# A Mamba-2 layer with LoRA FFN on eight cores: y of a half finished within one slot, output pair 3 in the next group's slot 1, opening written out

## The chip, the cores and the metric

The kernel runs on all eight cores of one Trainium2 chip. Each core computes 128 of the 2 x 512 tokens and shares nothing with the others. The time is the device time of the slowest core, in microseconds (us). The cores' spans lie between 504.2 and 509.5 us before the change.

## The reference, cut to what matters

```
h     = x * rsqrt(mean(x^2) + eps) * norm_w
proj  = h @ in_proj_w.T                     # gate 8192 | hidden 8192, B 1024, C 1024 | dt 128
hBC   = silu(causal_conv(proj[hidden, B, C], 4 taps))
dt    = softplus(dt + dt_bias); A_cs = cumsum(-exp(A_log) * dt)   # per head
y     = SSD scan of hidden, B, C over chunks of 128 tokens, with decays exp(A_cs_i - A_cs_j), + Dp * hidden
yg    = y * silu(gate)
y     = yg * rsqrt(mean over each of 8 groups of yg^2 + eps) * gnorm_w
x1    = layernorm(x + x + y @ out_proj_w.T)
out   = layernorm(x1 + x1 @ (kernel + lora_B.T lora_A terms) + bias)
```

There are 128 heads of 64 channels in 8 groups; the heads of a group share B and C.

## The kernel before

Work runs over 8 groups (g) of 10 **slots** (t); n = 10 g + t numbers the slot and its **tile** of 128 projected channels. Tile 0 of a group is B (bT), tile 1 is C for the core's own 128 tokens only (cT, the short tile), tiles 2 to 9 are the eight hidden tiles, numbered k = 0 to 63 over all groups. A **half** a of a group is four hidden tiles: halves 2g and 2g + 1.

Each of the five engines has its own program, written out by hand in order, and meets the others only through semaphores. An instruction that waits holds all behind it on its engine. In a slot n:

- SyncE (L257 to L359) loads: load_tile(n + 5), the gate weights, the decays of the next group (load_decay, two broadcasts of cs_scr), load_growth, and the output weights in pairs (load_out, two buffers).
- ScalarE (L606 to L778): split_tile(n + 2) rounds the weights to wch; conv_silu(n - 1); conv_last(n), the first tap of the convolution, read from PSUM bank (n + 1) % 2. Beside them stand split_out (woh of an output pair), gate_silu, magnitude and decay (abs and exp of the decays, in slots 7 and 8), y_hi and squares.
- VectorE (L780 to L1045): take_hidden of the tile before the last (hin), conv_rest(n) (three taps), and by slot the chain of y: take_own, take_past (slot 8 for half 2g, slot 2 of the next group for 2g + 1), add_parts, apply_gate (a slot later), then y_hi and squares on ScalarE, then y_lo and reduce_squares.
- GpSimd (L1047 to L1144): tile_lo and out_lo (rests of the weights), skip_part (dT), difference.
- TensorE (L361 to L604): turn_hidden (transposes of a tile once conv_silu is through), form_past, form_own, gate_tile, project(n), and after it project_out of an output pair in slots 3, 5, 7 and 9 of the next group. project and project_out multiply in three steps (high by high, high by low, low by high: L364 to L366). cross(g) in slot 3 multiplies C and B.

project(n) waits for the convolution of tile n - 2, since both use the same PSUM bank:

```
                elif m > 2:
                    pe.wait_ge(taps, m - 2)
```

form_past(k) waits for take_hidden(k); turn_hidden(k) for conv_silu of its tile; project_out for y_lo (ylo) and out_lo (wo_lo):

```
                pe.wait_ge(hev, k + 1)
                pe.wait_ge(silu, n + 1)
                pe.wait_ge(ylo, 2 * g + p // 2 + 1)
```

On VectorE the steps of slots 0 and 1 are, in order: y_lo(2(g - 1)), conv_rest of tile 0; take_hidden of the last tile, reduce_squares, conv_rest of tile 1.

The opening normalises x, transposes it, projects dt (project(-1)), and computes dt's softplus by a polynomial of ten steps on VectorE (L917 to L928), the sums pcs (L939) and their exps; from them come the decays (cs_scr, ecs_scr through DRAM, pdtd, tmq through TensorE: turn_decays, turn_inputs). lora_factor and lora_product form the LoRA part of the FFN's weights in bank 7, and take_product adds it to weff (ffn_w). After slot 79 come the last two output steps, two layernorms and the FFN.

Of the kernel before, what the change touches and what calls it, by code (L numbers as in the profile page):

```python
# [114 lines left out]
def build(nc, x, live, lora_gate, norm_w, w_tiles, w_c, w_gate, conv_tab, dt_bias, a_log, w_out,  # L115
          ffn_w, ffn_b, lora_a, lora_b, lora_as, lora_bs, ident, causal, rank_sel, cs_scr, ecs_scr, out):
    with ExitStack() as ctx:
# [70 lines left out]
        pe_, pp, prelu, pdt = (gy[:, i * SEQ:(i + 1) * SEQ] for i in range(4))  # L188
# [69 lines left out]
        def _(sp):  # L258
# [30 lines left out]
            def load_decay(g, h):  # L289
                need(sp, owd, 2 * (g - 2) + h + 1 if g > 1 else 0)  # L290
                lo = g * HPG + h * HH
                src = cs_scr[lo:lo + HH, :].rearrange("h t -> (h t)").unsqueeze(0)
                sp.dma_start(heads(g, h), src.to_broadcast([P, HH * P])).then_inc(ld_dec[h], 16)
# [26 lines left out]
            load_tile(6)  # L320
            sp.wait_ge(s_cs, NC)
# [6 lines left out]
            for g in range(NG):  # L328
                for t in range(NT):
                    n = g * NT + t  # L330
                    if n > 1 and n + 5 < NTILES + CT // 2:
                        load_tile(n + 5)
                    if n == 2:
                        sp.dma_start(la, lora_a).then_inc(s_la, 16)
                    if n == 3:
                        sp.dma_start(lb, lora_b).then_inc(s_lb, 16)
                        sp.dma_start(ra[RANK:2 * RANK, :], lora_as).then_inc(s_lsh, 16)
                        sp.dma_start(rb[RANK:2 * RANK, :], lora_bs).then_inc(s_lsh, 16)
                    if n == 4:
                        sp.wait_ge(s_scr2, 16)  # L340
                        load_growth(0)
                    if n == 5:
                        sp.dma_start(weff[:, :, :], ffn_w).then_inc(s_kern, 16)
                    if t > 1:
# [8 lines left out]
                    if t in (6, 8):  # L353
                        load_out(g * NPAIR + (t - 6) // 2)
# [7 lines left out]
        def _(pe):  # L362
# [176 lines left out]
            project(0)  # L539

            for g in range(NG):
                for t in range(NT):
                    n = g * NT + t
                    if n == 2:
                        gate_tile(0)
                        gate_tile(1)
                    if n == 3:
                        gate_tile(2)
                        gate_tile(3)
                    if n == 4:  # L550
                        turn_decays()
                        turn_inputs()
# [6 lines left out]
                    if t == 2 and g > 0:  # L559
# [5 lines left out]
                    if g == 0 and t in (5, 6, 7, 8):  # L565
                        gate_tile(t - 1)
                    if n > 0:
                        project(n)
                    if g > 0 and t in (3, 5, 7, 9):
                        project_out((g - 1) * NPAIR + (t - 3) // 2)  # L570
                    if n in (6, 7):
                        lora_factor(n - 6)
                    if n in (9, 10, 11, 12):
# [646 lines left out]
```

## Time and profile before

| | us |
|---|---|
| Median of 3 runs (511.16 to 512.38) | 511.16 |
| Profiled execution, device time | 511.37 |
| its slowest core (5), first to last instruction | 509.5 |
| TensorE matmuls busy on that core | 464.2 |
| VectorE busy | 344.7 |
| ScalarE busy | 273.6 |
| GpSimd busy | 272.4 |

Busy times are of the core with the longest span. Matmuls are pipelined, so that a matmul's record overlaps the next one's; the distance from start to start says what one costs. PEclk is the TensorE clock that was granted, as a share of 2.4 GHz: 0.5 is 1.2 GHz.

### The profile page before, as it was taken

How to read it: one execution, taken by the hardware profiler on the slowest of the kernel's cores; microseconds unless marked ns; L12 is line 12 of the kernel's file. 1: busy time of each engine (PE TensorE's matmuls, PEld its weight loads, DVE VectorE, ACT ScalarE, POOL GpSimd, SP SyncE). 2: the span in 40 equal slices, each digit the busy share in tenths (PEclk: the TensorE clock that was granted, in tenths of full speed). 3: DMA queues.
4: the chain of work that ended last, by engine and by line, in shares of the span. 5: the costliest groups of instructions: out<-in, count | busy, mean ns of one | idle time of the engine just before them, and what ended most of it. 6: DMA issues, size and time to landing. Idle time of an engine off the chain costs nothing.

```text
span 509.5 us, 7693 instructions; the slowest of 8 cores (504.2 to 509.5 us)
## 1 busy us (share of the span) xinstructions
PE 464.2 (91%) x2711; PEld 385.7 (76%) x2711; DVE 344.7 (68%) x538; ACT 273.6 (54%) x445; POOL 272.4 (53%) x234
## 2 busy tenths in 40 slices
PE   7847799799989999899989998999989998999674
PEld 3636667578878888788878887888878887888541
DVE  2493666678495877686686849586767767786543
ACT  4525544754764558365746486456737483643410
POOL 5503434367535882578355854587247825654701
PEclk9797999999998999899989999999989998999879
DMA  7409981177324954497517832474328532551000
GB/s 221 142 12 239 278 337 44 56 214 226 125 85 119 253 124 124 118 217 204 125 46 227 224 131 78 158 219 138 126 104 219 196 125 61 156 185 54 1 22 21
DMA packets 39093, 73.27 MB, mean 144 GB/s; under 512 B 4144, under 2 KB 12736, under 8 KB 38672
## 3 DMA queue, kind: packets, MB, share of 16 engines
q1 hardware_dynamic: 38640, 72.18, 49.0%
q10 hardware_dynamic: 288, 0.52, 0.4%
q8 instruction: 22, 0.36, 0.3%
q0 software_dynamic: 128, 0.09, 0.2%
q14 instruction: 15, 0.12, 0.1%
HBM read 72.38 MB, written 0.39 MB: 143 GB/s over the span
## 4 chain that ended last, share of the span: by engine, by line
PE 52%; DVE 26%; ACT 12%; issue 7%; DMA 1%; POOL 1%; DVEq 0%; POOLq 0%; ACTq 0%
DVE conv L793 14%; PE bank L364 10%; PE bank L365 10%; PE bank L366 10%; PE bank L434 8%; PE bank L448 4%; ACT conv L635 3%; DVE ygl L863 3%; DVE hin L808 3%; PE bank L461 3%; ACT dec L670 3%; ACT dec L666 3%; PE bank L421 2%; PE bank L412 2%; PE bank L500 1%
## 5 line engine op out<-in xcount | busy, mean ns | idle before, releaser
L793 DVE SCALAR_TENSOR_TENSOR conv<-bank,ctab,conv 128x511 f32<-128x511 f32 (+3 forms) x240 | 169.9, 708 | 125.1 <-ACT conv L635 119.3
L1056 POOL TENSOR_TENSOR wcl<-rawc,wch 128x512 fp32r<-128x512 f32 x77 | 99.0, 1287 | 92.7 <-ACT wch L615 92.7
L364 PE MATMUL bank<-hTh,wch 128*128 128x512 f32 x292 | 123.8, 424 | 3.6 <-DVE conv L793 1.9
L365 PE MATMUL bank<-hTl,wch 128*128 128x512 f32 x292 | 116.9, 401 | 0.0
L366 PE MATMUL bank<-hTh,wcl 128*128 128x512 f32 x292 | 116.5, 399 | 0.0
L1070 POOL TENSOR_SCALAR dT<-conv,ctab 128x128 f32<-128x128 f32 x64 | 61.1, 955 | 87.1 <-ACT conv L648 87.1
L635 ACT ACTIVATE conv<-bank,ctab 128x512 f32<-128x512 f32 x80 | 59.4, 743 | 82.0 <-PE bank L366 81.8
L648 ACT ACTIVATE conv<-conv 128x512 f32<-128x512 f32 x64 | 40.5, 632 | 87.6 <-DVE conv L793 87.6
L1062 POOL TENSOR_TENSOR wol<-rawo,woh 128x1024 fp32r<-128x1024 f32 x30 | 71.2, 2374 | 24.9 <-ACT woh L621 24.9
L434 PE MATMUL bank<-hTo,wgt 128*128 128x128 f32 x512 | 73.3, 290 | 0.0
L434 PEld LDWEIGHTS bank<-hTo,wgt 128*128 128x128 f32 x512 | 66.2, 203 | 3.6 <-issue 3.5
L364 PEld LDWEIGHTS bank<-hTh,wch 128*128 128x128 f32 x292 | 56.5, 194 | 14.4 <-DVE conv L793 2.1
L366 PEld LDWEIGHTS bank<-hTh,wcl 128*128 128x128 f32 x292 | 56.0, 192 | 13.7
L448 PE MATMUL bank<-cbT,hin 128*128 128x128 f32 x384 | 54.7, 279 | 12.7 <-DVE hin L808 12.7
L365 PEld LDWEIGHTS bank<-hTl,wch 128*128 128x128 f32 x292 | 56.3, 193 | 10.2
L448 PEld LDWEIGHTS bank<-cbT,hin 128*128 128x128 f32 x384 | 48.1, 192 | 14.1 <-DVE hin L808 13.4
L615 ACT CAST wch<-rawc 128x512 fp32r<-128x512 f32 x77 | 46.8, 609 | 0.7 <-DMA rawc<-w_tiles 0.7
L808 DVE TENSOR_TENSOR hin<-bank,tmq 128x512 f32<-128x512 f32 x64 | 43.5, 681 | 3.6 <-PE bank L421 3.6
L421 PEld LDWEIGHTS bank<-id_sb,conv 128*128 128x128 f32 x256 | 31.9, 141 | 12.0 <-issue 4.2
L421 PE MATMUL bank<-id_sb,conv 128*128 128x128 f32 x256 | 38.7, 274 | 1.0 <-DVE cbm L816 1.0
L621 ACT CAST woh<-rawo 128x1024 fp32r<-128x1024 f32 x30 | 31.1, 1038 | 0.0
L1078 POOL TENSOR_TENSOR dec<-dec,tmq 128x512 f32<-128x512 f32 x28 | 29.3, 1059 | 0.0
(112 smaller groups left out, 523.5 us busy)
## 6 DMA issues: line engine op xcount, KB each, us to landing
rawc<-w_tiles SPq DMA_DIRECT2D x73, 256.0 KB, 4.4
wgt<-w_gate SPq DMA_DIRECT2D x64, 256.0 KB, 3.3
rawo<-w_out SPq DMA_DIRECT2D x30, 512.0 KB, 4.7
dec<-cs_scr SPq DMA_DIRECT2D x16, 512.0 KB, 6.5
ecsb<-ecs_scr SPq DMA_DIRECT2D x16, 256.0 KB, 6.8
wcc<-w_c SPq DMA_DIRECT2D x8, 256.0 KB, 7.5
lab<-lora_a SPq DMA_DIRECT2D x1, 1024.0 KB, 11.0
lab<-lora_b SPq DMA_DIRECT2D x1, 1024.0 KB, 14.3
```

Of the source, the lines that this page charges most:

```text
L364: nc.tensor.matmul(out_, wh, xh, start=first, stop=False)
L365: nc.tensor.matmul(out_, wh, xl, start=False, stop=False)
L366: return nc.tensor.matmul(out_, wl, xh, start=False, stop=last)
L421: ins = nc.tensor.transpose(o[:, c * P:(c + 1) * P], conv[:, n % NCV, c * P:(c + 1) * P], id_sb[:, :])
L434: ins = nc.tensor.matmul(gbank[:, q * P:(q + 1) * P], wgt[:, k % NGW, kd, :], hTo[:, kd, HIST:], start=(kd == 0), stop=(kd == KD - 1))
L448: ins = nc.tensor.matmul(past[:, q * P:(q + 1) * P], src[:, c * P:(c + 1) * P], cbT[:, c * P:(c + 1) * P], start=(c == 0), stop=(c == PRE ...
L635: nc.scalar.activation(conv[:, n % NCV, 0:n_out], bank[(n + 1) % 2][:, skip:skip + n_out], ACT.Identity, scale=tab(g, w + TAPS - 1), bias= ...
L793: V.scalar_tensor_tensor(out=o, in0=i, scalar=tab(g, w + TAPS - 1 - s), in1=o, op0=ALU.mult, op1=ALU.add).then_inc(done, 1)
L808: V.tensor_tensor(hin[:, k % NIN, :].rearrange("p (c h n) -> p c h n", c=NC, h=2), bank[2 + i % 2][:, :].rearrange("p (c h n) -> p c h n", ...
L1056: G.tensor_tensor(wcl[:, i % NW].rearrange("p k n -> p (k n)"), rawc[:, i % NRAW, :], wch[:, i % NW].rearrange("p k n -> p (k n)").bitcast ...
L1062: G.tensor_tensor(wol[:, q % 2, :], rawo[:, q % 2, :], woh[:, q % 2, :].bitcast(F32), ALU.subtract).then_inc(wo_lo, 1)
L1070: G.tensor_scalar(dT[:, k % CT, :], conv[:, n % NCV, OWN:], tab(k // CT, CD + k % CT), None, ALU.mult).then_inc(skp, 1)
```

## The change

1. Half 2g: add_parts and apply_gate move from slot 9 to slot 8 on VectorE, y_hi and squares (ScalarE) and y_lo (VectorE) from slot 0 of the next group to slot 9, reduce_squares from slot 1 to slot 3.
2. Half 2g + 1: add_parts and apply_gate move from slot 3 to slot 2 of the next group, y_hi and squares from slot 4 to 3, y_lo from 5 to 4, reduce_squares from 6 to 5.
3. The fourth output pair of a group: project_out moves from slot 9 of the next group to slot 1 of the one after, split_out and out_lo from slot 7 to 9; the second pair's load moves from slot 8 to slot 0. The last group keeps its places.
4. Slots 0 to 5 of group 0 are written out in a new order on TensorE, ScalarE and VectorE. The loads of lora, tile 7 and gates 4 to 6 come earlier on SyncE; the two lora_factors come before slot 6, the lora_products in slots 7 to 10. pe_ moves to sq, since gate_silu(0) now writes its old place early. GpSimd's opening stays.

```diff
--- before.py
+++ after.py
...
-        pe_, pp, prelu, pdt = (gy[:, i * SEQ:(i + 1) * SEQ] for i in range(4))
+        pe_ = sq[:, 0:SEQ]
+        pp, prelu, pdt = (gy[:, i * SEQ:(i + 1) * SEQ] for i in range(1, 4))
...
                 need(sp, owd, 2 * (g - 2) + h + 1 if g > 1 else 0)
+                if g == 1:
+                    sp.wait_ge(dm0, h + 1)
...
             load_tile(6)
+            sp.dma_start(la, lora_a).then_inc(s_la, 16)
+            load_tile(7)
+            sp.dma_start(lb, lora_b).then_inc(s_lb, 16)
+            sp.dma_start(ra[RANK:2 * RANK, :], lora_as).then_inc(s_lsh, 16)
+            sp.dma_start(rb[RANK:2 * RANK, :], lora_bs).then_inc(s_lsh, 16)
+            for k in range(CT // 2, CT - 1):
+                load_gate(k)
             sp.wait_ge(s_cs, NC)
...
                     n = g * NT + t
-                    if n > 1 and n + 5 < NTILES + CT // 2:
+                    if 2 < n < NTILES + CT // 2 - 5:
                         load_tile(n + 5)
-                    if n == 2:
-                        sp.dma_start(la, lora_a).then_inc(s_la, 16)
                     if n == 3:
-                        sp.dma_start(lb, lora_b).then_inc(s_lb, 16)
-                        sp.dma_start(ra[RANK:2 * RANK, :], lora_as).then_inc(s_lsh, 16)
-                        sp.dma_start(rb[RANK:2 * RANK, :], lora_bs).then_inc(s_lsh, 16)
-                    if n == 4:
...
                         load_growth(0)
-                    if n == 5:
+                    if n == 4:
...
-                    if t > 1:
+                    if t > 1 and n > 4:
                         load_gate(g * CT + t - 2 + GATE_LEAD)
...
                         load_out((g - 1) * NPAIR + 1 + t // 2)
-                    if t in (6, 8):
-                        load_out(g * NPAIR + (t - 6) // 2)
+                    if t == 6:
+                        load_out(g * NPAIR)
+                    if t == 0 and g > 0:
+                        load_out((g - 1) * NPAIR + 1)
+                    if n == NTILES - 2:
+                        load_out(LAST * NPAIR + 1)
...
             project(0)
+            project(1)
+            for k in range(CT // 2):
+                gate_tile(k)
+            project(2)
+            cross(0)
+            project(3)
+            project(4)
+            lora_factor(0)
+            project(5)
+            turn_decays()
+            turn_inputs()
+            turn_hidden(0)
+            gate_tile(4)
+            turn_hidden(1)
+            gate_tile(5)
+            lora_factor(1)
...
             for g in range(NG):
-                for t in range(NT):
+                for t in range(6 if g == 0 else 0, NT):
                     n = g * NT + t
-                    if n == 2:
-                        gate_tile(0)
-                        gate_tile(1)
-                    if n == 3:
-                        gate_tile(2)
-                        gate_tile(3)
-                    if n == 4:
-                        turn_decays()
-                        turn_inputs()
                     if hidden_of(n - 2) is not None:
...
-                    if t == 2 and g > 0:
+                    if t == 2:
...
-                    if g == 0 and t in (5, 6, 7, 8):
-                        gate_tile(t - 1)
-                    if n > 0:
-                        project(n)
-                    if g > 0 and t in (3, 5, 7, 9):
+                    if n in (6, 7):
+                        gate_tile(n)
+                    if n in (7, 8, 9, 10):
+                        lora_product(n - 7)
+                    project(n)
+                    if g > 0 and t in (3, 5, 7):
                         project_out((g - 1) * NPAIR + (t - 3) // 2)
-                    if n in (6, 7):
-                        lora_factor(n - 6)
-                    if n in (9, 10, 11, 12):
-                        lora_product(n - 9)
+                    if g > 1 and t == 1:
+                        project_out((g - 1) * NPAIR - 1)
+                    if n == NTILES - 1:
+                        project_out(LAST * NPAIR - 1)
...
             conv_last(1)
+            split_tile(4)
+            conv_silu(0)
+            conv_silu(1)
+            gate_silu(0)
             conv_last(2)
+            split_tile(5)
+            take_cross(0)
+            conv_last(3)
+            conv_silu(2)
+            split_tile(6)
+            conv_last(4)
             act.wait_ge(s_cs, NC)
...
+            conv_silu(3)
+            act.wait_ge(s_ab, 1)
+            nc.scalar.copy(ra[0:RANK, :], bank[7][0:RANK, :]).then_inc(s_abc, 1)
+            split_tile(7)
+            conv_silu(4)
+            conv_last(5)
+
             for g in range(NG):
-                for t in range(NT):
+                for t in range(6 if g == 0 else 0, NT):
                     n = g * NT + t
-                    if g > 0 and t in (0, 4):
-                        y_hi(2 * (g - 1) + t // 4)
-                        squares(2 * (g - 1) + t // 4)
-                    if n > 1 and n + 2 < NTILES + 1:
+                    if t == 9:
+                        y_hi(2 * g)
+                        squares(2 * g)
+                    if g > 0 and t == 3:
+                        y_hi(2 * g - 1)
+                        squares(2 * g - 1)
+                    if n + 2 < NTILES + 1:
                         split_tile(n + 2)
-                    if n > 0:
-                        conv_silu(n - 1)
+                    conv_silu(n - 1)
                     if t == 3:
                         take_cross(g)
-                    if n in (7, 8):
-                        act.wait_ge(s_ab, n - 6)
-                        nc.scalar.copy((ra, rb)[n - 7][0:RANK, :], bank[7][0:RANK, :]).then_inc(s_abc, 1)
+                    if n == 6:
+                        act.wait_ge(s_ab, 2)
+                        nc.scalar.copy(rb[0:RANK, :], bank[7][0:RANK, :]).then_inc(s_abc, 1)
+                        magnitude(0, 0)
+                        magnitude(0, 1)
+                        decay(0, 0)
+                        decay(0, 1)
                     if t == 7 and 0 < g < LAST:
...
                     if n == NT:
...
-                    if g > 0 and t in (1, 3, 5, 7):
+                    if g > 0 and t in (1, 3, 5):
                         split_out((g - 1) * NPAIR + t // 2)
-                    if n == 3:
-                        gate_silu(0)
+                    if g > 0 and t == (7 if g == LAST else 9):
+                        split_out(g * NPAIR - 1)
                     if g > 0 and t == 5:
...
                         split_tile(NTILES + 2)
-                    if n > 2:
-                        conv_last(n)
-            y_hi(2 * LAST)
+                    conv_last(n)
...
-            squares(2 * LAST)
             split_out(LAST * NPAIR + 1)
...
                 steps += 1
-                if steps == 4:
+                if steps == 3:
                     dve.wait_ge(s_const, N_CONST * 16)
                     conv_rest(0)
-                if steps == 7:
                     conv_rest(1)
+                if steps == 8:
+                    conv_rest(2)
                 dve.wait_ge(s_poly, steps)
...
-            conv_rest(2)
+            conv_rest(3)
             dve.wait_ge(s_dec, PRE)
...
+            mask_cross(0)
+            conv_rest(4)
+            dve.wait_ge(s_tq, 1)
...
+            dve.wait_ge(s_tmq, PRE + 1)
+            take_hidden(0)
+            take_hidden(1)
+            conv_rest(5)
+            difference(0)
+            difference(1)
...
             for g in range(NG):
-                for t in range(NT):
+                for t in range(6 if g == 0 else 0, NT):
                     n = g * NT + t
-                    if hidden_of(n - 2) is not None and n > 5:
+                    if hidden_of(n - 2) is not None:
                         take_hidden(hidden_of(n - 2))
...
-                        if g > 0:
-                            times_cross(g, 0)
+                        times_cross(g, 0)
                     if t == 6 and g > 0:
...
+                    if n == 8:
+                        times_cross(0, 1)
                     if t == 8:
...
-                    if t == 9:
                         add_parts(2 * g)
                         apply_gate(2 * g)
-                    if t == 2 and g > 0:
+                    if t == 2:
                         take_own(2 * g - 1)
...
-                    if t == 2 and g > 1:
-                        add_out(g - 2)
-                    if t == 3 and g > 0:
+                        if g > 1:
+                            add_out(g - 2)
                         add_parts(2 * g - 1)
                         apply_gate(2 * g - 1)
-                    if g > 0 and t == 0:
-                        y_lo(2 * (g - 1))
+                    if t == 9:
+                        y_lo(2 * g)
+                    if g > 0 and t == 4:
+                        y_lo(2 * g - 1)
+                    if g > 0 and t == 3:
+                        reduce_squares(2 * (g - 1))
                     if g > 0 and t == 5:
-                        y_lo(2 * g - 1)
-                    if g > 0 and t == 1:
-                        reduce_squares(2 * (g - 1))
-                    if g > 0 and t == 6:
                         reduce_squares(2 * g - 1)
-                    if n in (10, 11, 12):
-                        take_product(n - 10)
-                    if n > 2:
-                        conv_rest(n)
-                    if n in (4, 5):
-                        take_hidden(n - 4)
-                    if n == 12:
-                        take_product(3)
+                    if n in (7, 8, 9, 10):
+                        take_product(n - 7)
+                    conv_rest(n)
+                    if n == 6:
+                        times_cross(0, 0)
                     if t == 1 and g > 1:
...
-                    if n == 4:
-                        difference(0)
-                        difference(1)
-                    if n == 6:
-                        times_cross(0, 0)
-                    if n == 7:
-                        times_cross(0, 1)
             take_hidden(NHID - 2)
-            y_lo(2 * LAST)
             take_hidden(NHID - 1)
...
-                    if g > 0 and t in (1, 3, 5, 7):
+                    if g > 0 and t in (1, 3, 5):
                         out_lo((g - 1) * NPAIR + t // 2)
+                    if g > 0 and t == (7 if g == LAST else 9):
+                        out_lo(g * NPAIR - 1)
                     if t == 1 and g > 1:
...
```

## Rows read from the trace of the kernel before

**Rows 1.** The page's first line

```profile
span 509.5 us, 7693 instructions; the slowest of 8 cores (504.2 to 509.5 us)
```

**Rows 2.** Stretches of core 5: length, busy PE, PEld, DVE, ACT, POOL (count), PEclk, DMA

```profile
0.00:53.00 53.00, 37.38 (x160) 27.65 (x161) 28.65 (x53) 22.40 (x43) 20.13 (x33) 0.87 0.58 159
...
159.20:214.00 54.80, 53.12 (x330) 45.96 (x330) 39.80 (x61) 32.38 (x52) 33.08 (x26) 0.97 0.59 151
...
482.00:509.50 27.50, 17.21 (x70) 10.65 (x68) 11.86 (x23) 2.38 (x6) 2.64 (x6) 0.85 0.06 20
...
39.90:44.10 4.20, 4.16 (x14) 3.68 (x15) 0.00 (x0) 2.00 (x4) 2.95 (x3) 0.50 1.05 220
```

**Rows 3.** Timeline of TensorE, first and last of the six waits before slot 2

```profile
151.77 0.94 PE L448 MATMUL bank<-cbT,hin 128*128 128x128 f32 x6 [1.68 <-DVE hin L808]
...
425.95 1.24 PE L448 MATMUL bank<-cbT,hin 128*128 128x128 f32 x6 [1.64 <-DVE hin L808]
```

**Rows 4.** Stretches behind the first of them on core 5, and around it on core 1

```profile
153.30:156.80 3.50, 3.50 (x19) 2.98 (x16) 2.87 (x7) 0.59 (x2) 3.50 (x3) 0.51 0.00 0
...
145.00:150.00 5.00, 3.33 (x30) 3.13 (x30) 4.86 (x9) 2.90 (x5) 1.97 (x3) 1.00 0.41 104
```

**Rows 5.** Timeline of VectorE, slots 0 and 1 of group 4

```profile
256.50 2.03 DVE L863 SCALAR_TENSOR_TENSOR ygl<-gy,ctab,ygh 128x128 fp32r<-128x128 f32 x4
258.46 2.31 DVE L793 SCALAR_TENSOR_TENSOR conv<-bank,ctab,conv 128x511 f32<-128x511 f32 x3
260.68 0.68 DVE L808 TENSOR_TENSOR hin<-bank,tmq 128x512 f32<-128x512 f32 x1
```

**Rows 6.** Timeline of ScalarE, slot 7 to slot 0

```profile
239.79 1.03 ACT L621 CAST woh<-rawo 128x1024 fp32r<-128x1024 f32 x1
...
243.88 0.63 ACT L648 ACTIVATE conv<-conv 128x512 f32<-128x512 f32 x1 [1.88 <-DVE conv L793]
...
245.47 1.28 ACT L670 ACT_TABLE_LOAD   x1
...
248.68 0.76 ACT L635 ACTIVATE conv<-bank,ctab 128x512 f32<-128x512 f32 x1
...
253.80 1.28 ACT L684 ACTIVATE ygh<-gy,ctab 128x128 fp32r<-128x128 f32 x4 [0.19 <-DVE gy L856]
254.98 0.61 ACT L675 ACTIVATE sq<-gy 128x512 f32<-128x512 f32 x1
```

**Rows 7.** Timeline of TensorE: starts of slots 8, 9, output pair, 0 and 1

```profile
241.13 0.60 PE L421 MATMUL bank<-id_sb,conv 128*128 128x128 f32 x4
...
247.16 0.60 PE L421 MATMUL bank<-id_sb,conv 128*128 128x128 f32 x4
...
251.96 0.39 PE L364 MATMUL bank<-woh,ygh 128*128 128x512 f32 x1
...
253.35 0.60 PE L421 MATMUL bank<-id_sb,conv 128*128 128x128 f32 x4
...
257.26 0.60 PE L421 MATMUL bank<-id_sb,conv 128*128 128x128 f32 x4
```

**Rows 8.** Timeline of TensorE, opening: cross(0), wait in slot 6, project(6), lora_factor(0)

```profile
39.94 2.08 PE L412 MATMUL bank<-cT,bT 128*128 128x128 f32 x8 [7.05 <-ACT cT L648]
...
58.74 0.94 PE L448 MATMUL bank<-cbT,hin 128*128 128x128 f32 x6 [2.71 <-DVE hin L808]
...
60.33 0.48 PE L364 MATMUL bank<-hTh,wch 128*128 128x512 f32 x1
...
63.21 3.60 PE L500 MATMUL bank<-lab,zz 128*128 128x512 f32 x8
```

**Rows 9.** Timelines of the end: ScalarE's silu of tile 79, project_out(28), project_out(29)

```profile
476.02 0.63 ACT L648 ACTIVATE conv<-conv 128x512 f32<-128x512 f32 x1 [1.21 <-DVE conv L793]
...
477.95 0.80 PE L364 MATMUL bank<-woh,ygh 128*128 128x512 f32 x1 [3.98 <-DVE ygl L863]
...
484.19 0.50 PE L364 MATMUL bank<-woh,ygh 128*128 128x512 f32 x1
```

More of the change, by code:

```diff
@@ L744, in _ @@
                         decay(g + 1, 1)
-                    if n == 6:
-                        magnitude(0, 0)
-                        magnitude(0, 1)
-                        decay(0, 0)
-                        decay(0, 1)
                     if n == NT:
@@ L947, in _ @@
                                 tails[:, c + 1:c + 2], ALU.add).then_inc(s_tail, 1)
-            conv_rest(2)
+            conv_rest(3)
             dve.wait_ge(s_dec, PRE)
             V.tensor_tensor(pdtd, pdec, pdt[:, 0:OWN], ALU.mult).then_inc(s_dtd, 1)
+            mask_cross(0)
+            conv_rest(4)
+            dve.wait_ge(s_tq, 1)
+            V.tensor_copy(tmq[:, F_CS, :], bank[5][:, 0:P])
+            V.tensor_copy(tmq[:, PRE, :], bank[5][:, P:2 * P]).then_inc(s_tmq, 1)
+            dve.wait_ge(s_tq, 2)
+            for c in range(PRE):
+                V.tensor_scalar(tmq[:, c, :], bank[4][:, c * P:(c + 1) * P],
+                                alive[:, c:c + 1], None, ALU.mult).then_inc(s_tmq, 1)
+            dve.wait_ge(s_tmq, PRE + 1)
[4 more added lines that the diff above has]
+            difference(1)
             for g in range(NG):
-                for t in range(NT):
+                for t in range(6 if g == 0 else 0, NT):
                     n = g * NT + t
-                    if hidden_of(n - 2) is not None and n > 5:
+                    if hidden_of(n - 2) is not None:
                         take_hidden(hidden_of(n - 2))
@@ L993, in _ @@
+                    conv_rest(n)
+                    if n == 6:
+                        times_cross(0, 0)
                     if t == 1 and g > 1:
                         take_sum(g - 2, bank[0][:, NORM_AT:NORM_AT + 1])
-                    if n == 3:
-                        dve.wait_ge(s_tq, 1)
-                        V.tensor_copy(tmq[:, F_CS, :], bank[5][:, 0:P])
-                        V.tensor_copy(tmq[:, PRE, :], bank[5][:, P:2 * P]).then_inc(s_tmq, 1)
-                        dve.wait_ge(s_tq, 2)
-                        for c in range(PRE):
-                            V.tensor_scalar(tmq[:, c, :], bank[4][:, c * P:(c + 1) * P],
-                                            alive[:, c:c + 1], None, ALU.mult).then_inc(s_tmq, 1)
-                        dve.wait_ge(s_tmq, PRE + 1)
@@ L1004, in _ @@
-                    if n == 4:
-                        difference(0)
-                        difference(1)
-                    if n == 6:
-                        times_cross(0, 0)
-                    if n == 7:
-                        times_cross(0, 1)
             take_hidden(NHID - 2)
-            y_lo(2 * LAST)
             take_hidden(NHID - 1)
```

## The prediction

> **What bounds the kernel now.** I read the page first, then the table of stretches, then the timelines of TensorE, VectorE and ScalarE over one group, the opening and the end. The span is 509.5 us [rows 1]. A middle group keeps TensorE busy for 53.12 of 54.80 us, the opening for 37.38 of 53.00, the end for 17.21 of 27.50 [rows 2]. So TensorE is the bound inside the groups, with one hole each, and chains of the other engines bound the two ends.
>
> The hole: after tile 1 of a group (the short tile of c) TensorE waits 1.68 us for VectorE's hin, which form_past of slot 2 reads. There are six like it, from 151.77 to 425.95, so 54.84 us apart [rows 3]. The granted clock is 0.51 in the 3.5 us behind the first of them [rows 4], that is 1.2 GHz for nearly all of it. Half of such a stretch of 3.4 us is lost: 1.7 us. So a hole costs 1.7 + 1.7 = 3.4 us of 54.84, and the pure work of a group is 51.4 us. Core 1 shows that the second part need not follow: it idles 5.00 - 3.33 = 1.67 us at the same place and keeps clock 1.00 [rows 4].
>
> Why hin is late: VectorE has y_lo (2.03) ahead of the convolution of slot 0 (2.31) and of take_hidden (0.68) [rows 5], and y_lo itself had to follow y_hi on ScalarE.
>
> **Groups 1 to 6.** The change moves y_hi (1.18 from start to start) and squares (0.6) of half 2g from slot 0 to the head of slot 9 on ScalarE, split_out (0.94) of the fourth pair from slot 7 to slot 9 [rows 6], y_lo from slot 0 to slot 9 on VectorE, add_parts and apply_gate (1.4) from slot 9 to slot 8, and project_out of the fourth pair from slot 9 (there 251.96 to 253.35, 1.39 us) to the next group's slot 1, where the hole is [rows 7]. The counts of instructions stay. I walk through it with times from the start of TensorE's slot 8 (241.13 before), taking start-to-start times from the rows.
>
> - ScalarE: split_out no longer stands ahead of conv_last of tile 7, which starts at -1.2 instead of -0.4. Silu of tile 7 starts at 1.96 instead of 2.75, then magnitude, a table load (1.28), two exps, and conv_last of tile 8 at 1.96 + (248.68 - 243.88) = 6.76 [rows 6]. That is the tight engine: it has no pause in this stretch.
> - VectorE: take_hidden, take_own, take_past, add_parts and apply_gate run from 1.85 to 5.1, ahead of the convolution of tile 8, which can start at 7.55 only, as it waits for ScalarE. So they cost nothing; with that cover gone they would cost their 1.4. The convolution ends at 9.8, y_lo at 12.3.
> - ScalarE in slot 9: y_hi and squares 7.46 to 9.16, table load to 10.46, silu of tile 8 to 11.0, split_out to 11.94, gate_silu to 12.42, conv_last of tile 9 there. Queued behind it: the convolution of tile 9 on VectorE, 13.2 to 15.45, and its silu, 15.56 to 16.25.
> - TensorE: slot 9 starts at 6.03 and takes 6.19 - 1.39 = 4.80; slot 0 would start at 10.83, but its turn_hidden needs silu of tile 8 and starts at 11.15: a wait of 0.3. Slot 0 takes 3.91 [rows 7], so slot 1 would start at 15.06, but needs silu of tile 9: a wait of 1.2. Slot 1 then takes 2.3 + 1.39 and ends at 19.95. VectorE's take_hidden of the last tile is through at 19.1 + 0.7 = 19.8, so form_past of slot 2 starts at 19.95, where before it started at 20.3 (151.77 + 2 x 54.84 = 261.45, less 241.13).
>
> So the waits shrink from 1.68 to 1.5 us and lie elsewhere, in two pieces of which the longer is 1.2. That gives 20.3 - 19.95 = 0.35 us a group, and 1.7 more if a wait of 1.2 leaves the clock up: 2.1, a period of 52.8. I take it that it does: 1.67 us has left it up on core 1 [rows 4]. The bounds of what is left as wait: from 0 (then 3.4 gained a group) to the present 1.68 (nothing gained). I take 1.5, since it comes from adding ScalarE's own rows. Slot 4 gets y_lo of the other half (2 us) and slot 3 y_hi and squares: tile 4's convolution ends 1.4 later, still 1.5 us before TensorE asks for it, because slot 5 is 6.19 long. SyncE: the fourth pair's load keeps its place, and the second pair's goes from slot 8 to slot 0 of the next group, behind GpSimd's out_lo of the fourth pair; its first reader is in slot 3. GpSimd's out_lo (2.4) moves with the pair and delays tile_lo of tile 2 to 15.7, needed at 22. Both cost nothing; they would if SyncE fell behind by two slots. Six periods: 6 x 2.1 = 12.6 us.
>
> **The opening.** Before, TensorE waits 7.05 us for the silu of c (39.94), 2.71 at 58.74 for hin [rows 8], and twice for shorter ones, 1.9 at 28.0 and 1.0 at 50.6; what runs from 39.9 to 44.1 runs at clock 0.50 [rows 2], 2.1 us lost. Together 14.8. The new order lets both silus and the first gate_silu go right behind the convolutions of tiles 0 and 1, which come one polynomial step earlier, so cross(0) follows project(2) at 30.4 instead of 39.94. Into the time in which the decay chain on VectorE and ScalarE runs (36 to 46 us) it puts projects 3 to 5 and the two lora_factors (3.45 each, 3.60 with the tail [rows 8]). In my walk project(4) ends at 37.0, lora_factor(0) at 40.5, project(5) waits 0.5 for the convolution of tile 3, gates 4 and 5 end at 47.0, lora_factor(1) at 50.5, and project(6) starts at 53.0 where before it started at 60.33 with 7.7 us less work behind it [rows 8]: 14.3 to 15.0 gained. Two table loads are added (silu set, exp set, back): one while ScalarE waits for a convolution, one on the decay chain.
>
> Slots 7 to 12 then give some back. VectorE there is full (take_products, times_cross, y_lo, add, gate and a convolution a slot), and TensorE waits some 1.4 and 0.6 us for take_product, 2.0 for hin before slot 12 (no output pair covers slot 1 of group 1), and 2.2 for silu of c, as ScalarE has exps, split_out and two table loads ahead of it. Before, the same stretch had some 4 us of waits. Also decays of group 0 are asked for at 40.5 instead of 37.4 and wanted at 49 instead of 53.3: if they take as long as before (to about 51) VectorE starts 2 us late and 0.6 gets through. I take 12.5 us gained up to cross(1). Bounds: 15, if none of this comes back, to 6, if loads of decays, lora and ffn_w land late.
>
> SyncE's queue: la, tile 7, lb, the shared rows and three gates now stand ahead of its wait for the decays' sums. All their own waits are over by 28 us, and the sums come at 38, so they hold nobody. The added waits on dm0 hold load_decay of group 1 until VectorE's differences (50 to 52); behind it stand output pair 0 and tile 12, wanted after 75.
>
> **The end.** project_out(28) waits 3.98 us for y_lo, and project_out(29) starts at 484.19 [rows 9]. With y_lo in slot 9 it is through before it is asked for. The rest hangs on silu of tile 79, as before at 476.02 [rows 9]: + 0.65, turn_hidden 0.45, form_past 0.65, sums 0.3, form_past 0.65, form_own 1.05 = 479.8. 4.3 us gained; the chain behind stays.
>
> **Sum.** 12.5 + 12.6 + 4.3 = 29.4 us. The profiled execution took 511.37 (span 509.5 and 1.9 around it), so 482.0; the median of the runs, 511.16, is 0.2 lower: 482 rounded.
>
> **The rivals.**
> - *The clock still falls in each group* (20%). For: in the six holes of this core it fell each time, and waits of 1.2 + 0.3 lie in the thinnest stretch (transposes, the short tile). Against: core 1 [rows 4]. Then 6 x 1.7 = 10 less is gained: 492. The Trainium skill, "TensorE: Matmul & The Clock Gate", section "A second HAM failure mode: psum-queue depth-cycling", says that short idles between groups of matmuls are enough to make the clock swing. By that rule this rival holds; core 1's row does not agree with it.
> - *No wait is left* (12%): ScalarE's chain in slots 8 and 9 comes out 1.5 us shorter than its rows added up, for what overlaps between neighbours. 6 x 1.5 = 9 us less: 473.
> - *The opening gives half* (12%): late loads or VectorE's queue in slots 6 to 12. 6 us instead of 12.5: 488.5.
> - *The wait only moves* (3%): the groups keep 54.8 us, because ScalarE's slots 8 and 9 cost what y_lo cost. 511.2 - 16.8 = 494.
> - *Slower* (3%): in slot 9 conv_last stands behind split_out, and that behind a load and project_out two pairs before. If it holds ScalarE, VectorE's convolution and then TensorE stand. All gains are gone when conv_last of tile 9 starts 5 us later than my 12.4 in each of six groups (6 x 5 = 30); at 6 us: 482 + 36 = 518. Against: nothing of ScalarE's rows adds up to that.
>
> **Chances.** My forecast 50%, its own range 477 to 487. The range 472 to 492 leaves out the last two rivals and half of the first, 16%. A difference under 0.3% can't be told from none. Faster 0.96, same 0.01, slower 0.03.
>
> **What would show it.** Right: cross(1) near 91 us instead of 104; crosses 52.8 us apart; no wait of form_past for hin from slot 12 on, instead waits of turn_hidden for silu of some 1.2 us; clock 1.00 in the middle groups; project_out(29) 27.5 us before the span's end or less, no wait for ygl ahead of project_out(28). Wrong: crosses 54 us apart, clock 0.97 there; idle ScalarE in slot 9; the differences of group 0 waiting for decays beyond 53 us.

## The result and the profile after

The profiled execution takes 490.38 us, against 511.37 before; the ratio is 0.9588 with a 95% interval of 0.9561 to 0.9614, that is 21 us. The median over all four runs is 494.83, because in two of them two cores of one die ran at a lower clock; the comparison, like every time below, leaves such runs out. Forecast were 482 us, a gain of 29.4. The measured time lies outside the forecast's own range of 477 to 487 and near the upper end of the wider one, 472 to 492: no rival came about as it was priced, and all three parts of the change gained less than forecast.

Two lines of the changed kernel's page; its slowest core is core 4. Then three of the eight cores:

```profile
span 488.4 us, 7695 instructions; the slowest of 8 cores (482.3 to 488.4 us)
...
PE 455.3 (93%) x2711; PEld 375.4 (77%) x2711; DVE 342.9 (70%) x538; ACT 275.6 (56%) x447; POOL 259.3 (53%) x234
```

```profile
core 3: 482.3 us, clock 0.989
core 4: 488.4 us, clock 0.982
core 5: 483.6 us, clock 0.984
```

The two instructions more than before are ScalarE's two added table loads.

Stretches of core 4, from the timeline's cross(1) (95.88) to cross(7) (415.80) and the end:

```profile
0.00:95.90 95.90, 82.69 (x408) 60.77 (x408) 61.20 (x99) 54.39 (x87) 38.71 (x50) 0.95 0.63 177
95.90:150.00 54.10, 52.47 (x328) 44.33 (x329) 41.64 (x64) 32.08 (x52) 32.42 (x27) 1.00 0.54 161
150.00:203.20 53.20, 51.84 (x330) 44.40 (x329) 39.18 (x62) 32.35 (x52) 31.30 (x26) 1.00 0.50 159
...
415.80:488.40 72.60, 61.13 (x337) 48.39 (x335) 44.33 (x72) 27.37 (x49) 31.60 (x28) 0.95 0.26 73
```

The granted clock is 1.00 in every group from cross(1) on, where the middle group had 0.97 before [rows 2]. TensorE's timeline, crosses first, then the waits of a middle group (the bracket is the idle time and who ended it):

```profile
95.88 0.80 PE L420 MATMUL bank<-cT,bT 128*128 128x128 f32 x5 [1.99 <-ACT cT L664]
150.01 0.72 PE L420 MATMUL bank<-cT,bT 128*128 128x128 f32 x5
203.18 1.05 PE L420 MATMUL bank<-cT,bT 128*128 128x128 f32 x8
...
241.77 0.63 PE L429 MATMUL bank<-id_sb,conv 128*128 128x128 f32 x4 [0.35 <-ACT conv L664]
246.89 0.63 PE L429 MATMUL bank<-id_sb,conv 128*128 128x128 f32 x4 [1.02 <-ACT conv L664]
...
250.76 0.83 PE L456 MATMUL bank<-cbT,hin 128*128 128x128 f32 x6
...
415.80 0.72 PE L420 MATMUL bank<-cT,bT 128*128 128x128 f32 x5
```

form_past of slot 2 (250.76) no longer waits, where it waited 1.68 us before [rows 3]. In its place turn_hidden waits for ScalarE's silu in slots 0 and 1. ScalarE from slot 8 to slot 9 in the same group shows why:

```profile
232.42 0.63 ACT L664 ACTIVATE conv<-conv 128x512 f32<-128x512 f32 x1 [1.88 <-DVE conv L824]
232.96 1.04 ACT L682 ACTIVATE dec<-dec 128x1024 f32<-128x1024 f32 x1
234.02 1.28 ACT L686 ACT_TABLE_LOAD   x1
235.31 2.01 ACT L686 ACTIVATE dec<-dec 128x1024 f32<-128x1024 f32 x2
237.23 0.76 ACT L651 ACTIVATE conv<-bank,ctab 128x512 f32<-128x512 f32 x1
237.89 1.27 ACT L700 ACTIVATE ygh<-gy,ctab 128x128 fp32r<-128x128 f32 x4
239.06 0.62 ACT L691 ACTIVATE sq<-gy 128x512 f32<-128x512 f32 x1
239.70 1.28 ACT L664 ACT_TABLE_LOAD   x1
240.99 0.63 ACT L664 ACTIVATE conv<-conv 128x512 f32<-128x512 f32 x1
241.53 1.03 ACT L637 CAST woh<-rawo 128x1024 fp32r<-128x1024 f32 x1
242.47 0.59 ACT L674 ACTIVATE gy<-bank 128x512 f32<-128x512 f32 x1
242.95 0.77 ACT L651 ACTIVATE conv<-bank,ctab 128x512 f32<-128x512 f32 x1
```

Not one pause in eleven microseconds: silu of tile 7, the decays, conv_last of tile 8, y_hi, squares, the table, silu of tile 8, split_out, gate_silu, conv_last of tile 9. This is the chain that the forecast walked through.

**Where the time came from**, slowest core of before (5) against slowest core of after (4), read from crosses and spans:

| | before | after | gained | forecast |
|---|---|---|---|---|
| start to cross(1) | 104.1 | 95.9 | 8.2 | 12.5 |
| cross(1) to cross(7) | 329.1 | 319.9 | 9.2 | 12.6 |
| cross(7) to the end | 76.3 | 72.6 | 3.7 | 4.3 |

The cores reach cross(1) between 100.1 and 105.6 us before (median 102.8) and between 89.8 and 95.9 after (median 92.0). The median core gains 10.8 there, and core 4 is late. Its timeline and clock say why:

```profile
57.57 2.02 PE L442 MATMUL bank<-hTo,wgt 128*128 128x128 f32 x8 [2.09 <-DMA wgt<-w_gate]
```

```profile
57.60:64.50 6.90, 6.90 (x17) 4.59 (x18) 3.73 (x5) 1.43 (x2) 1.69 (x2) 0.51 0.99 323
```

gate_tile(7) waits 2.09 us for its weights, which SyncE asked for at 44.3 us, behind the decays, ecsb (what load_growth loads) and ffn_w, and which took 13.2 us to land; behind the wait TensorE runs at 1.2 GHz for 6.8 us. From cross(0) to cross(1) core 4 takes 67.9 us, core 0, which has neither the wait nor a low clock there, 62.4. Core 1 waits 1.0 us at this place, cores 0 and 5 not at all.

### The profile page after: what moved, and what is told of

Same layout as the page of the kernel before. It is cut to its first block, busy times and chain, and to the rows that moved or that the text cites. A ratio compares the mean times of both kernels' runs of the same rounds, so it can differ in the third digit from the quotient of the medians.

```text
span 488.4 us, 7695 instructions; the slowest of 8 cores (482.3 to 488.4 us)
## 1 busy us (share of the span) xinstructions
PE 455.3 (93%) x2711; PEld 375.4 (77%) x2711; DVE 342.9 (70%) x538; ACT 275.6 (56%) x447; POOL 259.3 (53%) x234
## 4 chain that ended last, share of the span: by engine, by line
PE 61%; ACT 17%; DVE 10%; issue 5%; DMA 4%; POOL 1%; SPq 0%; POOLq 0%; ACTq 0%; DVEq 0%
PE bank L372 12%; PE bank L374 12%; PE bank L373 12%; PE bank L442 9%; DVE conv L824 8%; PE bank L456 5%; ACT conv L651 4%; PE bank L429 4%; DMA wgt<-w_gate 3%; ACT conv L664 2%; ACT dec L686 2%; ACT woh L637 2%; PE bank L469 2%; ACT ygh L700 2%; PE bank L420 2%
## 5 line engine op out<-in xcount | busy, mean ns | idle before, releaser
L1096 POOL TENSOR_SCALAR dT<-conv,ctab 128x128 f32<-128x128 f32 x64 | 47.8, 747 | 101.3 <-ACT conv L664 100.8
L664 ACT ACTIVATE conv<-conv 128x512 f32<-128x512 f32 x64 | 40.4, 632 | 92.8 <-DVE conv L824 92.7
L442 PE MATMUL bank<-hTo,wgt 128*128 128x128 f32 x512 | 69.6, 280 | 2.2 <-DMA wgt<-w_gate 2.1
L372 PEld LDWEIGHTS bank<-hTh,wch 128*128 128x128 f32 x292 | 55.8, 191 | 17.9 <-issue 5.7
L442 PEld LDWEIGHTS bank<-hTo,wgt 128*128 128x128 f32 x512 | 62.7, 194 | 5.0 <-issue 2.7
L456 PE MATMUL bank<-cbT,hin 128*128 128x128 f32 x384 | 53.3, 275 | 1.8 <-DVE hin L839 1.8
L429 PEld LDWEIGHTS bank<-id_sb,conv 128*128 128x128 f32 x256 | 30.7, 141 | 21.7 <-DVE hin L839 14.7
```

Source lines behind the costliest of these rows:

```text
L372: nc.tensor.matmul(out_, wh, xh, start=first, stop=False)
L429: ins = nc.tensor.transpose(o[:, c * P:(c + 1) * P], conv[:, n % NCV, c * P:(c + 1) * P], id_sb[:, :])
L442: ins = nc.tensor.matmul(gbank[:, q * P:(q + 1) * P], wgt[:, k % NGW, kd, :], hTo[:, kd, HIST:], start=(kd == 0), stop=(kd == KD - 1))
L456: ins = nc.tensor.matmul(past[:, q * P:(q + 1) * P], src[:, c * P:(c + 1) * P], cbT[:, c * P:(c + 1) * P], start=(c == 0), stop=(c == PRE ...
L664: nc.scalar.activation(dst, src, ACT.Silu).then_inc(silu, 1)
L1096: G.tensor_scalar(dT[:, k % CT, :], conv[:, n % NCV, OWN:], tab(k // CT, CD + k % CT), None, ALU.mult).then_inc(skp, 1)
```

## Experiments

Times are medians of the timed rounds and the profiled execution, and each ratio is to the kernel before on the same chip. Periods are the distances from cross to cross. A fall is a stretch in which the granted clock goes from 1.00 to 0.5, that is from 2.4 to 1.2 GHz.

**e_groups: the old opening with the new groups and end.** The kernel before with the change's edits of the groups and the end, without those of the opening:

```diff
-                    if g > 0 and t in (3, 5, 7, 9):
+                    if g > 0 and t in (3, 5, 7):
...
+                    if g > 1 and t == 1:
+                        project_out((g - 1) * NPAIR - 1)
...
-                    if g > 0 and t in (0, 4):
+                    if t == 9:
...
```

> The old opening with the new order of the groups and the end (y of a half in one slot, fourth pair in slot 1). Theory: the two halves of the change are independent, so this keeps what the groups and the end gave: crosses 53.2 us apart instead of 54.84, six periods 9 to 10 us, the end 3.7 us: 511.4 - 13 = 498 us (497 to 500), and cross(1) stays at 104 us. Rival (the opening must hand over early for the groups to gain): crosses stay 54.8 apart, 507 us or more.

Measured: 502.1 us, ratio 0.983 (0.980 to 0.987). Its periods from group 2 on are 53.1 to 53.2 on all cores, so the groups don't need the new opening. But the first period is 54.5 to 55.8, and cross(1) lies at 101.5 to 106.6, so it came out 4 us above the expected 498. The trace of core 2, its slowest, shows where this starts:

```profile
105.57 1.12 PE L513 MATMUL bank<-rab 64*128 64x512 f32 x2 [3.33 <-DVE weff L899]
```

Every core waits 3.3 us here for take_product, right ahead of cross(1), where the kernel before does not wait, and a fall follows on every core, which lengthens the first period. In slot 12 add_parts and apply_gate now stand ahead of take_product on VectorE; that they cause the wait is read from the order and was not tested.

**e_opening: the new opening with the old groups and end.** The same places of the changed kernel set back.

```diff
-                    if t == 9:
-                        y_hi(2 * g)
-                        squares(2 * g)
-                    if g > 0 and t == 3:
-                        y_hi(2 * g - 1)
-                        squares(2 * g - 1)
+                    if g > 0 and t in (0, 4):
+                        y_hi(2 * (g - 1) + t // 4)
+                        squares(2 * (g - 1) + t // 4)
...
```

> The new opening with the old order of the groups and the end. Theory: cross(1) at 90 to 96 us on all cores, crosses 54.84 us apart with the 1.68 us wait for hin and the low clock behind it, the 4 us wait for ygl at the end: 511.4 - 8 to - 12, 500 to 503 us. Rival: the opening's lead is lost again in group 1, 508 us or more.

Measured: 497.2 us, ratio 0.973 (0.970 to 0.977). cross(1) at 85.6 to 94.4; of 48 periods 41 are 54.8 to 54.9, and 7 are 53.25 to 53.33. The short ones are those in which the clock did not fall. Its 14.4 us and the 9.5 us of e_groups add to 23.9, the whole change brought 21: two halves that overlap little. The slowest core reached cross(1) at 94.4 here and at 95.9 in the whole change; where the rest of the 3 us lies was not separated.

**e_loads: gate 7 and tile 8 asked for ahead of the decays.** SyncE alone:

```diff
-            for k in range(CT // 2, CT - 1):
+            for k in range(CT // 2, CT):
                 load_gate(k)
+            load_tile(8)
             sp.wait_ge(s_cs, NC)
...
-                    if 2 < n < NTILES + CT // 2 - 5:
+                    if 3 < n < NTILES + CT // 2 - 5:
...
-                    if t > 1 and n > 4:
+                    if t > 1 and n > 5:
```

> The changed kernel, with the loads of gate 7 and tile 8 issued before the wait for the sums of the decays instead of behind the decays and ffn_w. Theory: the slowest core's lateness in the opening is the 2.1 us wait of gate_tile(7) for its weights and the low clock behind it (6.8 us at 0.5); both go, the spans of the cores come within 2.5 us of each other and the slowest is 484 to 485: 486 us instead of 490.4. Rival: another load of the same queue is late in its place (decays, ffn_w), the slowest core stays at 488: 490 us.

Measured: 487.3 us, ratio 0.953 (0.951 to 0.954). No engine of any core waits for a DMA for more than 0.1 us between 20 and 93 us any more; cross(1) lies at 89.0 to 92.8, the spans at 481.4 to 485.2 (3.8 apart, not 2.5). So the late weights were the slowest core's 3 us. The edit moves two loads, but in the changed kernel gate 7's is the only one that TensorE waited for between cross(0) and cross(1). Of the spread that is left, part is there at cross(0) (25.2 to 30.2; the slowest core, 6, has the latest), and part is a low clock between 68 and 89 us, which cores 0, 2, 3 and 5 have and the others don't: 63.9 us from cross(0) to cross(1) against 62.3. What causes either was not tested.

**e_late_split: split_out of the fourth pair behind conv_last of tile 9.**

```diff
-                    if g > 0 and t == (7 if g == LAST else 9):
+                    if g == LAST and t == 7:
                         split_out(g * NPAIR - 1)
...
                     conv_last(n)
+                    if 0 < g < LAST and t == 9:
+                        split_out(g * NPAIR - 1)
```

> The changed kernel, with split_out of the fourth pair behind conv_last of tile 9 in slot 9 instead of ahead of it (groups 1 to 6). Theory: the 1.02 us wait of turn_hidden in slot 1 for the silu of tile 9 is ScalarE's queue; conv_last of tile 9 comes 0.94 us earlier, the wait shrinks to 0.1, periods 52.2 instead of 53.16: 5.6 us less, 484.8 us. Rival (the wait has another end, the convolution on VectorE or the pair's weights, which now come later): below 1 us of gain, or project_out in slot 1 waits for wol instead.

Measured: 483.4 us, ratio 0.947 (0.942 to 0.951). From group 2 on the periods are 52.2 on all cores: 0.95 less each, what was worked out. Only the wait of 0.3 in slot 0 is left. So it is shown that ScalarE's order makes the wait of slot 1. Three cores of this run waited 2.0 to 2.4 us for gate 7 (cross(1) at 98.5 to 98.9), as it has the changed kernel's loads.

**e_pair_back: the fourth pair in its old slots, y's chain in the new ones.**

```diff
-                    if g > 1 and t == 1:
-                        project_out((g - 1) * NPAIR - 1)
-                    if n == NTILES - 1:
-                        project_out(LAST * NPAIR - 1)
...
-                    if g > 0 and t in (1, 3, 5):
+                    if g > 0 and t in (1, 3, 5, 7):
...
-                    if g > 0 and t == (7 if g == LAST else 9):
-                        split_out(g * NPAIR - 1)
```

> The changed kernel with the fourth pair back in its old slots (project_out in 9, split_out and out_lo in 7, second pair's load in 8), y's chain and the opening kept. Walk: no wait in slots 0 and 1, but form_past of slot 2 waits 1.6 us for hin, as the short slot 1 has no cover. Theory: that wait lies in one piece and lets the clock fall: crosses 54.6 to 54.8 apart where it falls, 53.2 where not: 496 to 499 us. Rival (moving the chain alone removes the wait): crosses 52.5 or less.

Measured: 488.6 us, ratio 0.955 (0.953 to 0.957). The wait for hin is back, in one piece of 1.28 us, on its slowest core once a group:

```profile
196.42 0.94 PE L452 MATMUL bank<-cbT,hin 128*128 128x128 f32 x6 [1.28 <-DVE hin L829]
249.46 0.94 PE L452 MATMUL bank<-cbT,hin 128*128 128x128 f32 x6 [1.28 <-DVE hin L829]
```

Yet the clock does not fall in any group, and the period is 53.04 to 53.08, shorter than the whole change's 53.16. So both the theory (a fall) and the rival (52.5 or less) miss: moving the chain alone is enough to keep the clock up. The pair's move fills the hole with an output pair, but its split_out goes where ScalarE has no pause, and that makes a wait of the same size.

**e_chain_back: y's chain in its old slots, the pair in the new ones.**

```diff
-                    if t == 9:
-                        y_lo(2 * g)
-                    if g > 0 and t == 4:
+                    if g > 0 and t == 0:
+                        y_lo(2 * (g - 1))
...
```

> The changed kernel with y's chain in its old slots, groups and end (add_parts and apply_gate in slots 9 and 3, y_hi and squares in 0 and 4, y_lo in 0 and 5, reduce_squares in 1 and 6), the pair's move and the opening kept. Walk with the rows of before: turn_hidden of slot 1 waits 1.0 for the silu of tile 9, then form_past of slot 2 another 1.0 for hin behind y_lo. Theory (both halves of the move are needed): crosses 53.7 to 53.9 us apart without a fall of the clock, the end back to 75 to 76.5 us: 490.5 + 4 + 3.5 = 498 us. Rival (the pair in slot 1 is what matters, the chain brings nothing): crosses 53.2 apart, 494 us.

Measured: 496.9 us, ratio 0.972 (0.969 to 0.976). Of its 48 periods 32 are 54.2, 13 are 53.1, and 3, all of group 1, are 55.8. The end takes 75.5 to 77.6. The clock does not tell the first two kinds apart. One of each, on core 0 and on core 1:

```profile
202.50:256.60 54.10, 51.81 (x329) 44.34 (x328) 40.71 (x61) 32.36 (x52) 33.34 (x26) 1.00 0.52 155
...
195.10:248.20 53.10, 51.89 (x329) 44.37 (x328) 39.60 (x61) 32.38 (x52) 33.49 (x26) 1.00 0.52 157
```

Both wait 0.9 us for the silu, but for hin the first waits 1.37 us and the second 0.28. The difference is the length of y_lo on VectorE, which stands ahead of hin:

```profile
245.25 2.83 DVE L893 SCALAR_TENSOR_TENSOR ygl<-gy,ctab,ygh 128x128 fp32r<-128x128 f32 x4
...
237.90 1.73 DVE L893 SCALAR_TENSOR_TENSOR ygl<-gy,ctab,ygh 128x128 fp32r<-128x128 f32 x4
```

In the longer one the last of the four instructions takes 1.43 us instead of 0.34, and ends 0.14 us after GpSimd's tile_lo, which runs from 246.66 to 247.93. The clock falls only in the three periods of 55.8, right behind cross(1). So the pair's move alone keeps the clock up in the groups too, and what the chain's move adds to it is the wait for hin, up to 1.1 us a group, and the end.

**e_twice: 0.94 us more on ScalarE in slot 9.**

```diff
+        spare = sb("spare", [P, LAST, 2 * D], mybir.dt.bfloat16)
...
+                if q % NPAIR == 3 and q < LAST * NPAIR - 1:
+                    nc.scalar.copy(spare[:, q // NPAIR, :], rawo[:, q % 2, :])
```

> The changed kernel with one more copy of the size of split_out (into a scratch tile in bf16, read by nobody) ahead of split_out of the fourth pair: 0.94 us more on ScalarE in slot 9 (slot 7 not, as group 7's is left out). Theory (ScalarE's queue in slot 9 ends the wait of slot 1, and a wait near 2 us lets the clock fall): the wait grows from 1.02 to 1.96, crosses 53.16 + 0.94 + 1.5 = 55.6 apart where the clock falls, 54.1 where it stays. Rival 1 (ScalarE has slack there): crosses stay 53.16. Rival 2 (the clock does not mind such a wait): 54.1 in all groups and clock 1.00.

Measured: 501.4 us, ratio 0.981 (0.978 to 0.984). Its slowest core, in a middle group:

```profile
243.78 0.63 PE L430 MATMUL bank<-id_sb,conv 128*128 128x128 f32 x4 [0.33 <-ACT conv L667]
249.85 0.63 PE L430 MATMUL bank<-id_sb,conv 128*128 128x128 f32 x4 [1.97 <-ACT conv L667]
```

The wait grew by the copy, 1.02 to 1.97, and the period to 54.10 where the clock stays and 55.77 where it falls: rival 1 is out. In group 1 the two values are 55.1 and 56.7. The clock falls in 15 of 48 periods, so neither the theory (a fall behind such a wait) nor rival 2 (none) holds as it was written.

**e_best: early loads, split_out and squares behind conv_last of tile 9.** e_loads and e_late_split together, and:

```diff
                     if t == 9:
                         y_hi(2 * g)
-                        squares(2 * g)
+                        if g == LAST:
+                            squares(2 * g)
...
-                    if 0 < g < LAST and t == 9:
-                        split_out(g * NPAIR - 1)
+                    if g < LAST and t == 9:
+                        if g > 0:
+                            split_out(g * NPAIR - 1)
+                        squares(2 * g)
```

> The changed kernel with three moves: early loads of gate 7 and tile 8 (as in e_loads), split_out of the fourth pair behind conv_last of tile 9 (as in e_late_split), and squares of half 2g behind that too (groups 0 to 6). Theory: the silu of tile 8 comes 0.55 us earlier, so the 0.35 us wait of slot 0 goes as well as the rest of slot 1's: crosses 51.8 us apart, cross(1) at 93 at most, the end 72.5: 93 + 312 + 72.5 + 2 = 479.5 us. Rival (VectorE or the weights take over as soon as ScalarE is free): crosses stay at 52.2, 482 us.

Measured: 477.0 us, ratio 0.932 (0.931 to 0.934), faster than both kernels of the case. From the list of cores its slowest and fastest, and then two crosses of core 0:

```profile
core 0: 475.0 us, clock 0.988
...
core 2: 473.3 us, clock 0.991
```

```profile
196.75 1.05 PE L421 MATMUL bank<-cT,bT 128*128 128x128 f32 x8
248.45 1.05 PE L421 MATMUL bank<-cT,bT 128*128 128x128 f32 x8
```

From group 2 on the periods are 51.7, with no wait of TensorE in a middle group: this is TensorE's pure work. All cores within 1.7 us of each other.

## Why the prediction was right or wrong

**The mechanism in the groups held, two sizes did not.** The walk through ScalarE's slots gave waits of 0.3 and 1.2 us before slots 0 and 1 and none before slot 2; measured are 0.35, 1.02 and none. e_late_split, e_twice and e_best each move the end of that wait by what ScalarE's rows say. The step that failed is the term of 2.1 us a group, "0.35 us a group, and 1.7 more". Measured is 54.84 - 53.16 = 1.68: the clock gave 1.56 of its 1.7, the waits 0.12 of their 0.35, and group 1 is longer by itself.

- The clock's part was sized at 1.7, half of a low stretch. In the kernel before, core 1 has two periods without a fall, 53.39 and 53.28, against 54.84: 1.56 for a steady group. The two periods were in the trace; I used core 1 only to show that the clock can stay up. Its crosses around the second:

```profile
374.09 1.05 PE L412 MATMUL bank<-cT,bT 128*128 128x128 f32 x8
427.37 0.38 PE L412 MATMUL bank<-cT,bT 128*128 128x128 f32 x2
```

```profile
374.10:427.40 53.30, 51.59 (x330) 44.61 (x329) 39.84 (x61) 32.44 (x52) 33.15 (x26) 1.00 0.52 156
```

- The waits' part was sized at 0.35. The same core-1 period gives 53.28 - 53.16 = 0.12. The waits did shrink by 0.31, but there are two now instead of one. Against the pure work of 51.70 (e_best), the 1.37 us of waits leave 0.09; what more it is was not separated. The pure work was put 0.3 too low, at 51.4.
- Group 1 was priced as the others. Its period is 54.13, 0.97 longer, and e_best has the same (52.7 against 51.7). In this group y_lo of slot 4 takes 2.15 us on every core, in the next one 1.13:

```profile
107.55 2.15 DVE L894 SCALAR_TENSOR_TENSOR ygl<-gy,ctab,ygh 128x128 fp32r<-128x128 f32 x4
...
160.49 1.13 DVE L894 SCALAR_TENSOR_TENSOR ygl<-gy,ctab,ygh 128x128 fp32r<-128x128 f32 x4
```

  One of its four instructions takes 1.36 us beside GpSimd's tile_lo, as in e_chain_back. TensorE's steps fall behind those of the next group by 0.32 us up to the turn_hidden of slot 15, ahead of this y_lo, and by another 0.64 at the turn_hidden and gate_tile of slot 16, behind it. Two runs without the long y_lo lack most of the 0.97: e_chain_back, whose y_lo of this half stands in slot 5, has 53.17 against 53.10, though it too waits 2.0 us for silu of c at cross(1); e_groups, whose y_lo takes 1.13 there, has 54.88, which is 53.3 without the one fall. So a backlog from the late cross(1) alone does not explain the 0.97. The long y_lo fits the 0.64 behind it, which no run proves, and the 0.32 ahead of it is open.

Together these make 9.2 us instead of 12.6.

That the clock would stay up was right, but the reason given was thin: core 1's waits of 1.67 us left it up in 2 of its 6 groups only, and over all cores a fall followed in 42 of 48. So this part of the outcome was in part luck, and why these waits keep the clock up stays open.

**Opening: the order's effect held, the loads did not.** cross(0) came at 28.0 (30.4 forecast), project(6) at 51.3 (53.0), and the waits nearly as walked: 1.1 us for the convolution of tile 3 (0.5 forecast), 1.7 for take_product (1.4 + 0.6), 1.8 for hin before slot 12 (2.0), 2.0 for silu of c (2.2). The median core gained 10.8 of the 12.5, the slowest 8.2. The failed step is the paragraph on SyncE's queue, which ends "behind it stand output pair 0 and tile 12, wanted after 75": I followed each new wait of the queue, and did not ask when gate 7, asked for at 44 behind the decays and ffn_w, is wanted (55.5). This is a part of the rival "the opening gives half" (late loads), with its cause shown by e_loads: 3 us on the slowest core, and the metric is the slowest core. I also summed core 5 against its own time, though the slowest core after need not be the same one.

**The end** gave 3.7 of 4.3. project_out(28) no longer waits for y_lo. Ahead of its first matmul TensorE is idle for 0.53 us for nothing that the profile shows, and turn_hidden waits 0.69 for silu of tile 79:

```profile
457.07 0.47 PE L372 MATMUL bank<-woh,ygh 128*128 128x512 f32 x1 [0.53 <-issue]
...
459.38 0.63 PE L429 MATMUL bank<-id_sb,conv 128*128 128x128 f32 x4 [0.69 <-ACT conv L664]
...
462.76 0.49 PE L372 MATMUL bank<-woh,ygh 128*128 128x512 f32 x1
...
468.22 0.80 PE L372 MATMUL bank<-wch,ygh 128*128 128x512 f32 x1 [3.82 <-DVE ygl L894]
```

From cross(7) to project_out(29) it takes 46.96 us instead of 51.0, 4.0 gained. The stretch behind it is 0.4 us longer (25.7 against 25.3), which was not followed up. The wait for the last half's ygl stays, 3.8 us.

**The rivals.** "The clock still falls in each group" is out: 1.00 in all groups. The Trainium skill's rule of short idles between groups of matmuls ("TensorE: Matmul & The Clock Gate", "A second HAM failure mode: psum-queue depth-cycling") does not agree with this trace, where waits of 0.35 and 1.02 us come in each group and the clock stays at 1.00. It agrees in part with e_twice, where a fall follows a wait of 1.97 in 15 of 48 groups. "No wait is left" did not happen, but e_best is that case: 51.7. "The wait only moves" did not happen as priced, since the groups did not keep 54.8 us; but in length the wait mostly did move (1.68 to 1.37), and 1.56 of a group's 1.68 us is the clock's.

## What to carry to other kernels

Walk the engine that has no pause through its new order, slot by slot, before a step is moved onto it: here the moved step that was to fill a hole (the output pair) brought its rounding into ScalarE's fullest slot and made a wait of the same size, and putting that one copy behind the next convolution was worth 0.95 us a group. When loads are moved, ask for each load behind the moved ones when it is wanted, and on all cores, as the slowest one is the time. A period in which a loss happens to be absent, on any core, prices that loss better than a share worked out from clock rows. When a step moves, look at what the other engines do beside it at its new place: y_lo took 2.03 us in its old slot, 1.13 in slot 9, and 2.15 in slot 4 of group 1.

## What the runs showed of the hardware

Whether the clock falls behind a wait does not follow from the length of the wait alone. In the kernel before, a wait of 1.68 us behind the short tile was followed by a fall in 42 of 48 groups over the eight cores. In e_twice a wait of 1.97 us ahead of the short tile was followed by one in 15 of 48. A wait of 1.28 in one piece (e_pair_back) had none, and neither had waits of 0.9 and 1.4 close to each other (e_chain_back). What decides it was not found. One fall costs 1.56 us in the kernel before, 1.67 in e_twice, and 1.57 in group 1 of e_chain_back (55.83 against 54.26).

The same four VectorE instructions of y_lo take 1.13, 1.73, 2.03, 2.15 or 2.83 us. Where one of the four was looked at beside GpSimd's tile_lo, it took 1.13 us (before), 1.36 (after, group 1) or 1.43 (e_chain_back) instead of 0.34, and ended 0.14 to 0.15 us behind the end of tile_lo. In e_chain_back tile_lo starts 0.01 us behind the fourth instruction of the long y_lo (core 0) and 0.02 us behind that of the short one (core 1), and only the first is held; what decides it was not found.
